# The opening of a two-layer kernel: clears, a table load and the first group's stacking loads rearranged

## What was changed

- VectorE clears one half of `QM` (that of even groups) at the start, behind the making of `w_minus`. It clears the other half behind `q_low(0)`.
- `v32` and `VV` are cleared by GpSimd, behind its first `c_low`, with a semaphore of their own.
- The table set of ScalarE is loaded at the end of the block of constants and no longer at the start of the attention block.
- Of group 0's twelve `QM` loads SyncE issues eight, and ScalarE the last four, behind the three `KS` loads. For group 0 alone these seven issues stand ahead of the logarithm of group 1.

```diff
+        def stack_queries(eng, p, var_):
+
+            src = scratch[p, 0, (0, 1, 0)[var_]].rearrange("(g h d) t -> h d g t", g=QG, h=HQ)
+            for hh in range(HQ):
+                a = 32 * var_ + DH * hh
+                eng.dma_start(QM[a:a + DH, p, :, hh, :], src[hh]).then_inc(stacked[p], 16)
...
-                if j == 0:
-                    sp.wait_ge(zeroed, 1)
-                for var_, half in enumerate((0, 1, 0)):
...
-                        nc.sync.dma_start(QM[a:a + DH, p, :, hh, :], src[hh]).then_inc(stacked[p], 16)
+                if j < 2:
+                    sp.wait_ge(zeroed, j + 1)
+                for var_ in range(NVAR if j else NVAR - 1):
+                    stack_queries(nc.sync, p, var_)
...
@@ def stack_keys(j):
+                if j == 0:
+                    act.wait_ge(zeroed, 1)
+                    stack_queries(nc.scalar, p, NVAR - 1)
...
@@ ScalarE, body
+                if t == 1 and i + 1 == 0:
+                    stack_keys(0)
                 if t == 1 and has(i + 2):
                     logarithm(i + 2)
-                if t == 1 and has(i + 1):
+                if t == 1 and i + 1 > 0 and has(i + 1):
                     stack_keys(i + 1)
...
-            nc.scalar.preload_act_table_set(TABLES)
             steps(body)
...
@@ GpSimd, body
                 if t == 0 and has(i + 2):
                     c_low(i + 2)
+                    if i + 2 == 0:
+                        nc.gpsimd.memset(v32[:].rearrange("p a b h e d -> p (a b h e d)"), 0.0).then_inc(v_zeroed, 1)
+                        nc.gpsimd.memset(VV[:].rearrange("p b u q g e d -> p (b u q g e d)"), 0.0).then_inc(v_zeroed, 1)
...
@@ VectorE
-            nc.vector.memset(QM[:].rearrange("p a b c d -> p (a b c d)").bitcast(I32), 0).then_inc(zeroed, 1)
-            nc.vector.memset(v32[:].rearrange("p a b h e d -> p (a b h e d)"), 0.0).then_inc(zeroed, 1)
-            nc.vector.memset(VV[:].rearrange("p b u q g e d -> p (b u q g e d)"), 0.0).then_inc(zeroed, 1)
+            def clear_queries(p):
+                nc.vector.memset(QM[:, p].rearrange("p b c d -> p (b c d)").bitcast(I32), 0).then_inc(zeroed, 1)
+
             nc.vector.tensor_scalar(W["minus"][:], W["ident"][:], -1.0, None, ALU.mult).then_inc(minus_made, 1)
+            clear_queries(0)
...
                 if t == 3 and has(i + 2):
                     q_low(i + 2)
+                    if i + 2 == 0:
+                        clear_queries(1)
...
@@ shared_constants, ScalarE
             nc.scalar.activation(W["gf"][:], A[:, at_a["gf"]], ACT.Tanh).then_inc(by_act, 1)
+            nc.scalar.preload_act_table_set(TABLES)
```

More of the change, by code:

```diff
@@ L54 @@
 SEMAPHORES = """
-x_loaded0 x_loaded1 ctx_loaded0 ctx_loaded1 zeroed q_done k_done v_done v_out qk_stored stacked0 stacked1
+x_loaded0 x_loaded1 ctx_loaded0 ctx_loaded1 zeroed v_zeroed q_done k_done v_done v_out qk_stored stacked0 stacked1
 scored maxed shifted exped halved minus_made summed inverted v_scaled pv_done x1_done scores_ready w_loaded0
@@ L123, in attention @@
         own_loaded, zeroed, ctx_summed = sem("own_loaded"), sem("zeroed"), sem("ctx_summed")
+        v_zeroed = sem("v_zeroed")
         x_hi, x_lo, c_hi, c_lo = sem("x_hi"), sem("x_lo"), sem("c_hi"), sem("c_lo")
@@ L183, in stack @@
                 need(sp, scored, TPG * (j - 1))
-                if j == 0:
-                    sp.wait_ge(zeroed, 1)
-                for var_, half in enumerate((0, 1, 0)):
-                    src = scratch[p, 0, half].rearrange("(g h d) t -> h d g t", g=QG, h=HQ)
-                    for hh in range(HQ):
-                        a = 32 * var_ + DH * hh
-                        nc.sync.dma_start(QM[a:a + DH, p, :, hh, :], src[hh]).then_inc(stacked[p], 16)
+                if j < 2:
+                    sp.wait_ge(zeroed, j + 1)
+                for var_ in range(NVAR if j else NVAR - 1):
+                    stack_queries(nc.sync, p, var_)
             for i in range(-4, G):
@@ L285, in pv @@
                 if n == 0:
-                    pe.wait_ge(zeroed, 3)
+                    pe.wait_ge(v_zeroed, 2)
                 pe.wait_ge(v_scaled, n + 1)
@@ L387, in v_evac @@
                 if j == 0:
-                    act.wait_ge(zeroed, 2)
+                    act.wait_ge(v_zeroed, 1)
                 for hh in range(2):
@@ L479, in scale_v @@
                 if n == 0:
-                    pool.wait_ge(zeroed, 3)
+                    pool.wait_ge(v_zeroed, 2)
                 nc.gpsimd.tensor_tensor(VV[:, b, :, :, 0:3:2].rearrange("p u q g e d -> p (u q) g (e d)"),
```

## The program it belongs to

```python
x = x + jnp.tanh(g_xattn[0]) * _L0_xattn_ref(_layernorm(x, axis=-1), ctx_1024, ctx_1024, ...)
...
q = (queries @ Wq + bq).reshape(N, L, H, D)
k = (keys @ Wk + bk).reshape(N, S, H, D)
v = (values @ Wv + bv).reshape(N, S, H, D)
sm = jnp.einsum('nlhd,nshd->nlhs', q, k) / math.sqrt(D)
sm = jax.nn.softmax(sm, axis=1)
attn = jnp.einsum('nlhs,nshd->nlhd', sm, v).reshape(N, L, H * D)
return attn @ Wo + bo
```

## Where the time went without the edit

| | before |
|---|---|
| median of 3 runs | 515.55 us (512.39 to 520.7) |
| the profiled execution's own time | 518.05 us |
| its span, the slowest core (core 5) | 516.3 us |
| spans of the 8 cores | 506.5 to 516.3 us |
| busy of that span: TensorE (PE) / VectorE (DVE) | 438.3 us / 373.1 us |
| busy of that span: ScalarE (ACT) / GpSimd (POOL) | 357.0 us / 324.6 us |
| granted TensorE clock, 11 to 37 us and 37 to 75 us | 0.75 and 0.72 |
| granted TensorE clock, 75 to 150 us | 1.00 |

### Its profile

The page is one execution under the profiler, slowest core; times in us unless marked ns, Lnnn a source line. Parts: engine busy times, 40 slices in busy tenths (PEclk is TensorE's granted clock), DMA queues, the critical chain, the costliest instruction groups (busy, mean ns, idle before and its releaser), DMA issues. The chain is left out here.

```text
span 516.3 us, 15451 instructions; the slowest of 8 cores (506.5 to 516.3 us)
## 1 busy us (share of the span) xinstructions
PE 438.3 (85%) x5951; PEld 252.4 (49%) x5951; DVE 373.1 (72%) x896; ACT 357.0 (69%) x662; POOL 324.6 (63%) x363
## 2 busy tenths in 40 slices
PE   1468798989989999998764998999999889877996
PEld 1132355555545555555442566667777554322331
DVE  5914698988978988889667778687465668666663
ACT  3344577878877878777325988999987579666553
POOL 0123488887888877787537888999986000850655
PEclk9955799999999999999889899998899979999999
DMA  4154655565556566653003010111000000000000
GB/s 117 41 114 133 202 158 177 175 160 170 147 127 162 139 151 171 181 136 101 23 1 92 23 48 27 54 40 48 30 1 2 0 1 1 2 0 0 1 20 23
DMA packets 33414, 41.29 MB, mean 80 GB/s; under 512 B 4483, under 2 KB 26395, under 8 KB 33340
## 3 DMA queue, kind: packets, MB, share of 16 engines
q1 hardware_dynamic: 26428, 34.00, 23.0%
q10 hardware_dynamic: 6912, 6.29, 5.3%
HBM read 31.37 MB, written 8.91 MB: 78 GB/s over the span
## 5 line engine op out<-in xcount | busy, mean ns | idle before, releaser
L533 DVE TENSOR_REDUCE mx<-P 128x16 bf16<-128x1024 f32 x64 | 77.5, 1212 | 28.4 <-PE P L268 26.2
L912 POOL TENSOR_TENSOR HL<-HS,HH 128x512 f16<-128x512 f32 x72 | 82.9, 1161 | 12.3 <-ACT HH L857 11.3
L472 POOL TENSOR_TENSOR zh<-ES 128x512 f32<-128x512 f32 x64 | 81.7, 1277 | 11.7 <-ACT ES L407 11.5
L407 ACT ACTIVATE ES<-P 128x1024 f32<-128x1024 f32 x64 | 65.4, 1022 | 10.9 <-PE P L278 10.7
L855 ACT ACTIVATE HS<-P,WR 128x512 f32<-128x512 f32 x72 | 50.4, 700 | 10.3 <-PE P L740 9.7
L481 POOL TENSOR_TENSOR VV<-v,rz 128x256 f32<-128x256 f32 x64 | 39.7, 620 | 26.9 <-DVE rz L545 20.0
L460 POOL TENSOR_TENSOR x<-xg,x 128x512 f16<-128x512 f32 x16 | 18.6, 1163 | 55.5 <-ACT x L354 49.5
L763 PE MATMUL P<-WH,HH 128*128 128x128 f16 x288 | 52.9, 222 | 0.0
L763 PE MATMUL P<-WH,HL 128*128 128x128 f16 x288 | 52.9, 222 | 0.0
L763 PE MATMUL P<-WL,HH 128*128 128x128 f16 x288 | 52.9, 222 | 0.0
L268 PE MATMUL P<-QM,KS 96*64 96x256 f16 x512 | 42.9, 292 | 10.8 <-DMA QM<-qk_scratch 8.9
(11 more groups left out here) (357 smaller groups left out, 1347.4 us busy)
## 6 DMA issues: line engine op xcount, KB each, us to landing
qk_scratch<-qk SPq DMA_DIRECT2D x32, 256.0 KB, 4.1
QM<-qk_scratch SPq DMA_DIRECT2D x192, 32.0 KB
KS<-qk_scratch ACTq DMA_DIRECT2D x48, 128.0 KB
WR<-in_experts SPq DMA_DIRECT2D x9, 514.5 KB, 3.8
xg<-in_xT SPq DMA_DIRECT2D x16, 256.0 KB, 4.8
cg<-in_ctxT SPq DMA_DIRECT2D x16, 256.0 KB, 5.0
WR<-in_experts SPq DMA_DIRECT2D x8, 384.0 KB, 4.1
X<-in_xT SPq DMA_DIRECT2D x1, 512.0 KB, 6.4
```

Of the source, the lines that this page charges most:

```text
L407: nc.scalar.activation(ES[:, n % ERING], s, ACT.Exp, scale=DH ** -0.5 / WSCALE ** 2).then_inc(exped, 1)
L472: nc.gpsimd.tensor_tensor(zh[:, n % ZRING], e[:, :, 0:L // 2], e[:, :, L // 2:L], ALU.add).then_inc(halved, 1)
L533: nc.vector.tensor_reduce(mx[:, n % 2], S[n % 2].rearrange("p u (h l) -> p (u h) l", l=L), AX.X, ALU.max).then_inc(maxed, 1)
L912: nc.gpsimd.tensor_tensor(HL[:, n % 2, c], HS[:, n % 2, c], HH[:, n % 2, c], ALU.subtract).then_inc(low_done, 1)
```

## Forecast, written ahead of the run

The prediction took a latency chain before the first scores, with no engine full, to set the opening's time. Clears and table load give 4.4 us, perhaps up to 6 with the loads: 515.55 - 4.9 = 510.6 us, range 505.5 to 515.0 us.

## Timing with the edit

The edit saved 1.2% of the run time.

| | before | changed |
|---|---|---|
| median of all runs made beside each other | 517.16 us (512.39 to 520.7) | 510.5 us (507.57 to 511.71) |
| ratio to before, 95% interval | 1 | 0.9877 [0.984, 0.9914] |
| span, slowest core | 516.3 us (core 5) | 509.7 us (core 1) |
| mean span of the 8 cores | 510.7 us | 504.8 us |

The change makes the kernel 1.2% faster, about 6.4 us; the interval reaches from 4.4 to 8.3 us. That is outside the noise and under 2%. In some executions the cores of one die run at a lower granted clock and the time is longer; the ratios in this document leave these executions out, the medians don't.

A forecast was written before the change was run, and what follows sets the result against it.

The forecast's parts named there:

- The first step: Opening, before the query scaling: VectorE freed by about 17 us saves 3.2 us, the 1.28 us table load goes, together 4.4 us.
- The second step: Group 0's query loads on two queues: 1.5 to 1.8 us alone, but little arrives, as `v_proj` of group 1 comes later.
- The third step: Behind the first scores: everything runs in fixed order, so their shift, 39.09 to about 34.5 us, reaches the end almost whole.
- the sum: Whole kernel: 4.4 us gained, perhaps up to 6 us, written as 515.55 - 4.9 = 510.6 us.
- The way to the slower side: Attention block: logarithm and exponential swap tables in each of 16 groups, 41 us more, about 552 us; slower by over 2% 0.03.

## Review

### Why the prediction was right, and where its terms were off

**The main cause.** VectorE's clears stood between the query projection and its scaling. Before, VectorE cleared 6.88 + 2.62 + 0.70 us of buffers ahead of its first real work and reached the first query scaling at 23.7 us, in the mean of the cores. Moving the clears alone brought that to 20.4 us, the first scores 4.15 us earlier, and the time to 0.9919 of before. Putting the clears back into the otherwise changed kernel took the whole gain away: 0.9999 of before. The moved clears cost nothing that shows, since their new places are idle: in the slowest core of the changed kernel 3.19 us remain free between VectorE's first clear and the scaling, 3.77 us behind its second clear and 3.51 us behind GpSimd's.

**The first step, 3.2 us for the clears and 1.28 us for the table load, was right in size.** Measured at the first scaling: 3.3 us for the clears and 1.35 us for the table load on top of them. The two add up to 4.5 us, where the prediction wrote 4.4. It added them without saying that the second depends on the first. Alone, beside unmoved clears, the table load and the shared loads left the first scaling at 23.8 us and the time at 0.9999.

The prediction takes the table load's price from its duration of 1.28 us. With the load ahead of the first conversion, the load started at 10.51 us and the conversion at 11.80 us in the slowest core of the kernel with the clears alone moved; in the means of the cores the conversion started at 12.10 us with the load ahead and at 10.81 us without it. Both make it 1.29 us. The Trainium skill (ScalarE: Activation LUTs, section "What ACT_TABLE_LOAD costs") gives about 1283 ns for the load, with which the trace agrees, and about 1380 ns of drain beside it, of which nothing shows here. ScalarE was idle ahead of this load, so this isn't the case of a switch between busy stretches.

**The second step, that the loads on two queues bring little, was right.** The prediction said that seven issues on ScalarE ahead of the logarithm of group 1 would delay it by about 2 us, that `v_proj` of group 1 would follow, and that TensorE would then have to finish that before the first scores. With the loads shared, the logarithm came 2.2 us later and `v_proj`'s last matmul 2.6 us later, at 32.31 us; the first scores followed at 32.37 us, against 32.48 us with all loads on one queue, which is no difference beside the spread of the cores. The wait for loads was exchanged for work in TensorE's order. At the end the two kernels measure 0.9877 and 0.9892, with overlapping intervals.

The Trainium skill (DMA: Bandwidth & Descriptors, section "Issuing engines are not separate DMA queues") says that starting transfers on several engines saves only the time of issuing, since all run on the same DMA engines. The trace agrees in that the saving is in the issues: 3.57 us in place of 5.46 us on SyncE's queue. The 2.2 us by which ScalarE's next work comes later is what this case paid for it.

**The third step, that the opening's shift reaches the end almost whole, was right in its outcome; its reason is not shown.** The first scores came 5.35 us earlier, the last tile 5.8 us and the mean span 5.8 us. The reason given was that everything behind the first scores runs in a fixed order from there. But a lead does not always pass through. In the changed kernel with one 512 KB load moved two groups later, the maximum over tile 8 came another 3.2 us earlier, and by tile 32 nothing of that was left; that kernel measured 0.9909 of before. Why the opening's lead stayed and this one didn't is open.

**Where the sum was off.** The prediction put the first scores 4.4 us earlier, or a little more, and took 4.9 us for the whole; no term of it gives the 0.5 us between the two. At the first scores 5.35 us were measured. For the whole the ratio makes it 6.4 us, with an interval of 4.4 to 8.3 us, so at the end the miss is within the noise. Most of what was missing at the first scores lies between the scaling and them: with the clears alone moved the scaling came 3.3 us earlier but the scores 4.15 us. The logarithm of group 1, and with it the key loads right behind it, came 4.2 us earlier.

Of these 4.2 us the earlier scaling gives 3.3. The traces show where the other 0.85 us come from. Ahead of it stand two f32 matmuls on TensorE. These are the rows of the kernel before (core 5), with the row of `v_proj` of group 0 ahead of them:

```profile
25.33 0.28 PE L253 MATMUL P<-w_v_rows,w_one_rows 128*64 128x64 f16 x2 [4.69 <-DVE qk L528]
...
28.93 2.07 PE L232 MATMUL P<-sq,w_mean 128*128 128x512 f32 x2 [0.69 <-ACT sq L364]
```

And the same with the clears alone moved (core 1):

```profile
21.68 0.27 PE L258 MATMUL P<-w_v_rows,w_one_rows 128*64 128x64 f16 x2 [1.53 <-DVE qk L537]
...
25.29 1.13 PE L237 MATMUL P<-sq,w_mean 128*128 128x512 f32 x2 [0.69 <-ACT sq L369]
```

Before, TensorE waited 4.7 to 5.2 us for the late VectorE ahead of `v_proj` of group 0, and from 25 to 30 us its granted clock was 0.50, the lower of its two levels, in six of the eight cores. With the clears moved it waited 1.53 us, and the granted clock of the same stretch was 0.50 in one core and 0.97 to 1.00 in the other seven. Where it was 0.50, in either kernel, the logarithm started 7.2 us behind the scaling, and elsewhere 5.8 to 6.3 us. So in six of the eight cores of the kernel before, the logarithm lost about 1 us more to the lower clock, and the prediction had no term for that. That the longer wait brought the clock down is likely but not shown: among three cores with the same wait of 4.7 us the clock was 1.00, 0.73 and 0.50. Nor is it isolated how much of this reached the first scores, whose wait the trace puts down to the query loads; from the issue of these loads to the scores 8.8 us passed before and 8.1 us with the clears moved.

That the median came out at 510.5 us, beside the predicted 510.6 us, is in part luck: the median of before rose from 515.55 to 517.16 us with its fourth execution, while the gain was 1.5 us larger.

**The way to the slower side didn't come.** The prediction had named a rival in which the table set, loaded in the block of constants, is lost in the attention block and swapped in each of the 16 groups, for 41 us more. The set does hold there. The traces of both kernels hold eight table loads in all, and ScalarE's busy time is 357.2 us against 357.0 us.

### What to carry to other kernels

In this opening no engine was full (in the slowest core of the kernel before none was busy for more than 57% of the time from 11 to 33 us), and the late one could be told by its reaching its first dependent work without an idle bracket. That is the first thing to look for in another opening. One-off clears were free behind that work and on an engine that was idle then, cut to what the first group needs. Parts of such a change don't simply add: an earlier start of the chain was worth nothing until the late engine was freed. Sharing issues between two engines brought next to nothing here, since the second engine's own next work, a logarithm on the way to TensorE, had no slack for them: seven issues, 3.2 us of them in the slowest core, put it 2.2 us later.

### What the runs showed of the hardware that was not expected

- A clear takes GpSimd as long as VectorE: 2.65 against 2.62 us for 128x3072 f32, and 0.73 against 0.70 us for 128x768.
- GpSimd's conversions of x and ctx took 1.15 us each with VectorE's 3.47 us clear beside them, against a mean of 1.16 us over the 16 groups: no slowdown of GpSimd by the clear shows.
- The twelve query issues of group 1 on SyncE's queue take 5.44 to 5.46 us in the odd cores and 4.07 to 4.08 us in the even ones, in all six kernels. For later groups the even cores take 4.07 to 5.8 us, and the odd ones never less than 5.44 us. What makes the difference isn't shown. In the changed kernel the wait of group 1's first tile is longest in the odd cores, 2.35 to 4.13 us against 1.33 us or none in the even ones.
- After the same wait of 4.7 us ahead of `v_proj` of group 0, the granted clock of TensorE from 25 to 30 us was 1.00, 0.73 and 0.50 in three cores of one execution of the kernel before.
